# Two transformer layers on one core: seven PSUM banks as one pool, shared out by a table

## The edit

Seven banks (all but `psC`) become one tensor `psP`. Every user of a bank, of whatever kind, is a tenant of a table `TENANTS`: a slot at which it starts, a slot at which it is thought to be empty again (start plus a stay in `STAYS`, 2 to 4 slots, longer for F2), and its key. `banks_of` walks through the table and gives each tenant the bank whose planned end is the earliest. PE then waits, for every tenant, until the tenant before it in that bank is emptied. The table has 1,204 tenants, 180 of them dense. The order of the instructions stays as it was on all five queues; 1,072 of PE's instructions wait for another semaphore or another count. DVE's division of a context waits, in addition, for its own division before.

```diff
+POOL_BANKS = 7
+STAYS = {"S0": 2, "S1": 2, "E0": 2, "E1": 2, "context": 3, "channels": 3, "max": 3, "V": 3, "O": 3, "T2": 3, "F10": 3, "F11": 3, "F2": 2,
+         "ada": 3, "T1": 3, "QK": 4}
...
+def steps_of(phase, b):
+    if phase == "X":
+        for s in range(STEPS):
+            yield s - AHEAD, -3, STAYS["S0"], (0, b + 1, "S", s, "s_drained")
+            yield s, -2, STAYS["E0"], (0, b + 1, "E", s, "e_done")
...
+def feed_forward_starts(at, which, f1, step, f2, per):
+    slot = 0
+    for f in range(FC if which else 0):
+        slot = max(slot, f1[f])
+        yield slot, STAYS["F10" if not which[0] else "F11"] + step, (*which, "F1", f, "va"[which[0]])
+        slot = max(slot, f1[f] + step)
...
+def banks_of(tenants):
+    left, last, banks = [-Y_SLOTS] * POOL_BANKS, [None] * POOL_BANKS, []
+    for n, (_, end, _) in enumerate(tenants):
+        i = left.index(min(left))
+        banks.append((i, last[i]))
+        left[i], last[i] = end, n
+    return banks
...
-        psS = ps("psS", [P, 2, S])
-        psE = ps("psE", [P, 2, S])
         psC = ps("psC", [P, S])
-        psM = ps("psM", [P, S])
-        psD = ps("psD", [P, 2, S])
+        psP = ps("psP", [P, POOL_BANKS, S])
...
             def bank(l, b, kind, i):
...
-                if n >= 2:
-                    wait_emptied(pe, *BANKS[n - 2][:4])
-                return psD[:, n % 2, :]
+                if BANK_OF[n][1] is not None:
+                    wait_emptied(pe, *BANKS[BANK_OF[n][1]][:4])
+                return psP[:, BANK_OF[n][0], :]
...
             def scores0(b, s):
...
-                if n >= 2:
-                    pe.wait_ge(s_drained, n - 1)
-                if b and s < 2:
-                    pe.wait_ge(e_done, e_no(0, b, 0) - 1 + s)
-                pe.matmul(psS[:, n % 2, :], q6[0:ROWS, h, t * P:(t + 1) * P], k6[0:ROWS, h, :], start=True, stop=True).then_inc(s_filled, 1)
+                pe.matmul(bank(0, b, "S", s), q6[0:ROWS, h, t * P:(t + 1) * P], k6[0:ROWS, h, :], start=True, stop=True).then_inc(s_filled, 1)
...
             def turn(b, s):
-                n = e_no(0, b, s)
-                if n >= 2:
-                    pe.wait_ge(e_done, n - 1)
+                dst = bank(0, b, "E", s)
                 wait_shifted(pe, b, s)
...
             def divide_by_sums(l, b, g):
-                rows = psM[:, :].rearrange("p (t j e) -> p t j e", t=T, e=QW)
+                rows = bank_of(l, b, "context", g).rearrange("p (t j e) -> p t j e", t=T, e=QW)
                 dve.wait_ge(raw_turned, group_no(l, b, g) + 1)
...
+                if group_no(l, b, g):
+                    dve.wait_ge(ctx_normed, group_no(l, b, g))
```

More of the change, by code:

```diff
@@ L94 @@
 }
-def bank_starts():
[L99 to L119, removed]
@@ new lines, in tail_starts, with second_norm_starts @@
+def tail_starts(at):
+    for i in range(2 if at.late else 0):
+        yield at.late[2][i], STAYS["V"], (*at.late[:2], "V", i, "v")
+    if at.tail:
+        yield at.turn, STAYS["context"], (*at.tail, "context", NG - 1, "ctx_normed")
+        yield at.turn + 2, STAYS["channels"], (*at.tail, "channels", 1, "ctx_ready")
+        for i in range(2):
+            yield at.out[i], STAYS["O"], (*at.tail, "O", i, "v")
+def second_norm_starts(at):
+    for c in range(C if at.tail else 0):
+        yield at.t2, STAYS["T2"], (*at.tail, "T2", c, "a")
@@ new lines, in feed_forward_starts, with projection_starts @@
+def feed_forward_starts(at, which, f1, step, f2, per):
[4 more added lines that the diff above has]
+        slot = max(slot, f1[f] + step)
+    for i in range(2 if which else 0):
+        yield f2[i], second_slot(at, f2[i], 2 * FC - 1, per) - f2[i] + STAYS["F2"], (*which, "F2", i, "v")
+def projection_starts(at):
+    if at.pre:
+        if not at.pre[0] and at.ada is not None:
+            yield at.ada, STAYS["ada"], (*at.pre, "ada", 0, "a")
+        for c in range(C):
+            yield at.t1, STAYS["T1"], (*at.pre, "T1", c, "a")
+        for i in range(2 * C):
+            yield at.qk + i * at.qk_by, STAYS["QK"], (*at.pre, "QK", i, "v")
+        for i in range(2 if at.v else 0):
+            yield at.v[i], STAYS["V"], (*at.pre, "V", i, "v")
@@ new lines, in bank_starts @@
+def bank_starts():
+    begun = 0
+    for (phase, b), at in PLANS.items():
+        starts = list(steps_of(phase, b))
+        for turn, stream in enumerate((tail_starts(at), second_norm_starts(at), feed_forward_starts(at, at.ffn, at.f1, at.step, at.f2, at.per),
+                                       feed_forward_starts(at, at.early, at.g1, at.g_step, at.g2, at.g_per), projection_starts(at))):
+            slot = 0
+            for due, stays, key in stream:
+                slot = due if phase == "start" else max(slot, due)
+                starts.append((slot, turn, stays, key))
+        if (phase, b) == ("Y", 0):
+            starts = [(-1 if slot <= 2 and turn >= 0 else slot, turn, *rest) for slot, turn, *rest in starts]
@@ L120, in bank_starts @@
         starts.sort(key=lambda start: (math.ceil(start[0]), start[1]))
[L121 to L126, removed]
+        for slot, _, stays, key in starts:
+            yield begun + slot, begun + slot + stays, key
+        begun += Y_SLOTS
 def second_slot(at, start, n, per):
@@ L133, in second_slot @@
     return room[int(n / per)]
+def banks_of(tenants):
[5 more added lines that the diff above has]
+    return banks
+PHASES = [key for key in PLANS if key[0] in "XY"]
+TENANTS = list(bank_starts())
+BANKS = [key for _, _, key in TENANTS]
+BANK_OF = banks_of(TENANTS)
+BANK_NO = {key[:4]: n for n, key in enumerate(BANKS)}
 def place(l, b):
@@ L158, in emptied, with filled @@
     return sum(key[4] == BANKS[n][4] for key in BANKS[:n + 1])
+def filled(n):
+    return sum(len(key[4]) == 1 for key in BANKS[:n + 1])
 def tile_of(s):
@@ L317, in col @@
             return cols[:, at:at + 1]
[L319 to L326, removed]
         def out_rows(b):
@@ L747, in keep_turned @@
                     dst = hT2 if kind == "T2" else hT
-                    act.activation(dst[:, c, :], psD[:, n % 2, :], ACT.Identity, scale=scale, bias=shift).then_inc(drained_a, 1)
+                    act.activation(dst[:, c, :], psP[:, BANK_OF[n][0], :], ACT.Identity, scale=scale, bias=shift).then_inc(drained_a, 1)
             def keep_ada(b):
@@ L762, in keep_high @@
                 wait_bank(act, l, b, "QK", i)
-                act.activation(part[:, c, x, 0, :], psD[:, n % 2, :], ACT.Identity, bias=col(l, "bk" if x else "bq", c)).then_inc(high_ready, 1)
+                act.activation(part[:, c, x, 0, :], psP[:, BANK_OF[n][0], :], ACT.Identity, bias=col(l, "bk" if x else "bq", c)).then_inc(high_ready, 1)
             def gate0(b, f):
@@ L932, in inner @@
                 n = BANK_NO[l, b, "F1", f]
-                mm = pe.matmul(psD[:, n % 2, :], w1[:, c, f * P:(f + 1) * P], hT2[:, c, :], start=c == 0, stop=c == C - 1)
+                mm = pe.matmul(psP[:, BANK_OF[n][0], :], w1[:, c, f * P:(f + 1) * P], hT2[:, c, :], start=c == 0, stop=c == C - 1)
                 if c == C - 1:
@@ L1030, in turn_context @@
                 n = group_no(l, b, g)
-                dst = m_bank(ctx_normed, n + 1)
+                dst = bank(l, b, "context", g)
                 pe.wait_ge(raw_ready, n + 1)
```

105 lines of the change are left out of this document (49 added, 56 removed).

## The computation

```python
# layer 0
x = _ln(src) * (1.0 + scale) + shift          # scale, shift from the time step
scores = jnp.einsum('bhqd,bhkd->bhqk', q / math.sqrt(HEAD_DIM), k) + attention_bias
scores = jnp.where(src_mask, -jnp.inf, scores)
ctx = jnp.einsum('bhqk,bhkd->bhqd', softmax(scores), v)
x = x + (ctx @ Wo + bo)
x = x + _gelu2((_ln(x) * g2 + beta2) @ W1 + b1) @ W2 + b2
# layer 1: causal attention, exact gelu, and at the end
return x + g * (x2 - x)
```

## Where the time went without the edit

| | before |
|---|---|
| runs | 940.27, 939.19, 935.02 us; median 939.19 |
| span of the profiled execution, first to last instruction | 935.3 us |
| PE busy | 807.9 us (86%) |
| DVE, ACT, POOL busy | 582.9, 497.3, 435.7 us |
| mean granted TensorE clock | 0.948 |

### One profiled run, no edit

One profiled execution on the slowest core, in us unless ns is written; L12 is line 12 of the kernel. 1 busy time (PEld: TensorE's weight loads), 2 busy tenths in 40 slices (PEclk: granted clock), 3 DMA queues, 4 the chain that ended last, 5 costly groups with the idle time before them and its releaser, 6 DMA issues.

```text
span 935.3 us, 14634 instructions
## 1 busy us (share of the span) xinstructions
PE 807.9 (86%) x4860; PEld 489.1 (52%) x4860; DVE 582.9 (62%) x1662; ACT 497.3 (53%) x883; POOL 435.7 (47%) x445
## 2 busy tenths in 40 slices
PE   6798888899969998878998789998999898688978
PEld 2455556467533654555555345675656363434646
DVE  6689766765767663786657846667745654645121
ACT  1388876666603366768623456577732426065521
POOL 4789896854201546798102647397201122023220
PEclk8899999999978998989999999999999999898979
DMA  7897985345650136645911056456521126100000
GB/s 242 196 322 214 303 243 152 116 125 155 174 106 1 46 79 159 201 138 178 261 35 46 23 136 161 137 188 214 118 42 46 47 69 154 28 1 2 2 23 22
DMA packets 80062, 114.75 MB, mean 123 GB/s; under 512 B 7707, under 2 KB 43375, under 8 KB 79987
## 3 DMA queue, kind: packets, MB, share of 16 engines
q1 hardware_dynamic: 79987, 113.81, 43.6%
HBM read 86.33 MB, written 2.10 MB: 95 GB/s over the span
## 4 chain that ended last, share of the span: by engine, by line
PE 61%; DVE 15%; ACT 10%; issue 7%; POOL 3%; DMA 2%; SPq 2%; DVEq 0%; ACTq 0%; POOLq 0%
PE psD L933 11%; PE psD L945 11%; PE psE L967 7%; PE psC L980 5%; PE psS L959 4%; PE psC L1025 4%; PE psD L905 4%; PE psD L921 3%; ACT tiles L696 3%; ACT prob L705 3%; DVE tiles L1384 2%; PE psD L912 2%; PE psS L995 2%; DMA qk<-work 2%; DVE xh L1306 2%
## 5 line engine op out<-in xcount | busy, mean ns | idle before, releaser
L569 POOL TENSOR_TENSOR tiles<-tiles,mask_neg 128x512 f32<-128x512 f32 x256 | 298.5, 1196 | 69.8 <-DMA tiles<-in_fside_Bx16xSxS 57.6
L1384 DVE CUSTOM_DVE_ANT_0 tiles<-psS,tiles 128x512 f32<-128x512 f32 x256 | 173.3, 687 | 119.7 <-PE psS L959 104.8
L705 ACT ACTIVATE prob<-psE 128x512 f32<-128x512 f32 x256 | 151.0, 598 | 75.5 <-PE psE L967 67.1
L696 ACT ACTIVATE tiles<-tiles,rmax 128x512 f32<-128x512 f32 x224 | 162.2, 726 | 47.9 <-DVE rmax L1384 47.7
L967 PE MATMUL psE<-ident,tiles 128*128 128x128 f32 x1024 | 161.9, 282 | 14.5 <-ACT prob L705 13.5
L967 PEld LDWEIGHTS psE<-ident,tiles 128*128 128x128 f32 x1024 | 125.9, 144 | 64.7 <-ACT prob L705 35.4
L615 POOL TENSOR_SCALAR_AFFINE_SELECT prob<-prob 128x256 f32<-128x256 f32 x128 | 50.3, 417 | 192.5 <-ACT prob L717 192.5
L933 PE MATMUL psD<-hT,w 128*128 128x512 f32 x256 | 128.7, 626 | 10.1 <-DVE work L1350 7.0
L1399 DVE CUSTOM_DVE_ANT_0 junk<-psS,later 128x128 bf16<-128x128 f32 x192 | 82.5, 444 | 84.5 <-PE psS L995 84.0
L945 PE MATMUL psD<-w,work 128*128 128x256 f32 x512 | 130.7, 384 | 2.7 <-ACT hT L748 2.4
L959 PE MATMUL psS<-qk 96*128 96x512 bf16 x256 | 100.9, 396 | 26.4 <-DVE rmax L1384 20.4
(11 more groups left out here) (122 smaller groups left out, 1025.3 us busy)
## 6 DMA issues: line engine op xcount, KB each, us to landing
tiles<-in_fside_Bx16xSxS SPq DMA_DIRECT2D x256, 256.0 KB, 3.2
qk<-work SPq DMA_DIRECT2D x96, 256.0 KB, 5.2
w<-in_L_cond_W SPq DMA_DIRECT2D x12, 1024.0 KB, 5.5
res<-in_x SPq DMA_DIRECT2D x4, 512.0 KB, 5.6
out<-x SPq DMA_DIRECT2D x3, 512.0 KB, 3.0
mask_u<-in_mask_Bx1xSxS_bk SPq DMA_DIRECT2D x4, 256.0 KB, 4.6
qk<-mT SPq DMA_DIRECT2D x64, 3.0 KB
prob<-in_L_cond_W_ada SPq DMA_DIRECT2D x1, 512.0 KB
```

What stands on the lines that cost most here:

```text
L569: pool.tensor_tensor(tile(b, s), tile(b, s), mask_neg[:, tile_of(s)[1], :], ALU.add).then_inc(masked, 1)
L696: act.activation(tile(b, s), tile(b, s), ACT.Identity, scale=-1.0, bias=rmax[0][:, s:s + 1]).then_inc(shifted_a, 1)
L705: act.activation(prob0[:, part_no % 2, j, :, s % 2 * P:(s % 2 + 1) * P], psE[:, e_no(0, b, s) % 2, :].rearrange("p (k q) -> p k q", k=T), ...
L1384: dve.tensor_tensor_reduce(tile(b, s), psS[:, n % 2, :], tile(b, s), 1.0, -3e38, ALU.add, ALU.max, rmax[0][:, s:s + 1]).then_inc(s_drained, 1)
```

## Measured

Change in run time: -1.0%.

| | before | after |
|---|---|---|
| median of four runs each, us | 938.07 (935.02 to 940.27) | 927.20 (926.19 to 935.05) |
| ratio, 95% interval | | 0.9897 (0.9854 to 0.9940) |
| span of the profiled execution, us | 935.3 | 924.4 |
| PE busy / idle (span less busy), us | 807.9 / 127.4 | 795.4 / 129.0 |
| mean granted TensorE clock | 0.948 | 0.945 |

The account below looks back on a forecast made before the run. PE was taken as nearest the bound, busy 807.9 of 935.3 us, with 59.0 us of bank waits as ceiling. Gains of 20 less new waits of 10.5 give -9.5 from 939.2, rounded to 930 us; range 908 to 948.

Parts of the forecast that it names:

- The gains: PE's bank waits: turning of tiles 1, layer 0 scores 8, layer 1 scores and turned scores 5.5, feed-forward 5.5 us.
- The new waits: Steps taking banks that dense products held: 30 late places, 20.6 us by the old timeline, half taken as cost, 10.5.
- PE's idle time falls from 127 to about 117: Sign of being right, on TensorE over the profiled execution; idling as much as before would mean waits only moved.
- The scores' waits for maxima: Layer 0 scores waiting for DVE's maxima, 20.4 us before: less than 15 us was the sign of being right.
- the turns' waits for shifted tiles: Turns would wait for tiles that ACT has shifted, which they hardly did before (0.9 us).
- the stop at 502.72: Feed-forward's second products waited 2.36 us for a bank ACT empties; 1.30 would go, the turned scores then waiting.
- The turns: Turning of the tiles, 13.5 us idle for ACT's exponentials: ACT sets the rate of plain steps, so only 1 us gained.
- The turns' waits for exponentials stay near 13 us: Sign of being right, at the turning of the tiles: freed banks would hardly reduce these waits for ACT.
- DVE, ACT and POOL within 1%: Sign of being right: busy times of these three engines change by no more than 1%.
- No change: Rival: waits only move, gains of 10 us equal the new waits, 939 us; chance 0.17.
- Slower by dense drains: Rival: steps stop behind undrained dense products; 29 places at full price cancel the 20 us gain, 42 give 948; chance 0.23.
- Clock: Rival: scattered waits thin PE's work and lower its clock in two or three stretches, losing 7 to 10 us, 939; chance 0.04.

Follow-up runs that it names:

- The table without late waits: The change, with each bank thought empty when the profile of the kernel with dense stays 3 slots longer showed it emptied: 905.1 us, 0.9634 of the kernel before.
- a lead of four: Scores of layer 0 four steps ahead of turns, not three, with bank-emptying times measured on the long-stay kernel with that lead: 898.8 us, 0.9592 of the kernel before.
- seven tables: The change and six variants of its table, sharing six or seven banks at a lead of three: lateness 0.3 to 74.4 us, medians 905.1 to 980.3 us.

## Afterwards

### Why the prediction came out right

**The gains were mis-sized.** "Gains: 1 + 8 + 5.5 + 5.5 = 20". The table without late waits is 33.8 us below its before (938.9 to 905.1). That is not the change's own gain taken by itself, since its table differs in other places too, but the change's 10.9 and its 20.6 of lateness at full price give 31.5, near the same. So, by that line, freed banks win a half more than I took; no run has them without any new wait.

**The new waits were mis-sized too.** "I take half, 10.5": the end that I kept for the range, 20.6, is what the line gives, and the change lies 22.1 above the table with 0.3. In spans (924.4 and 904.3) the 20.1 are 13.1 of idle and 7.0 of busy time. The groups shown would have pleased me: there turns and scores idle 4.1 + 2.3 + 3.2 + 1.6 = 11.2 for dense products, near the 10 that I named. But each group names three releasers only, and over all places it is 18.0, most of the 20.6; the half that I took off was not there. Both errors are of 10 to 12 us and of opposite sign, so the net of -9.5 against -10.9 is luck in its size.

**"PE's idle time falls from 127 to about 117" failed.** It went to 129.0, and I had written that in this case waits only moved. They did move, to shifted tiles, and still 10.9 us were won, in time that the page counts as busy. The step that failed is the first: idle time as what an edit of waits can win. It leaves out what a stop hides under a product's modelled end. The scores' waits for maxima (2.8, under 15), the turns' waits for shifted tiles and the stop at 502.72 came as I had named them.

**The turns.** That ACT sets the rate of plain steps held: the score at 108.64 is the next after 107.54, 1.10 us, near the 1.09 of the earlier trace rows. "The turns' waits for exponentials stay near 13 us" did not: with the bank free they became waits for the shifted tile of the same engine. The size (1 us) rested on the rate, which was read rightly; the sign by which to see it was not.

**The feed-forward's wait** was worked out to 0.03 us, with its follower (1.03 at 497.50). **DVE, ACT and POOL within 1%** held for ACT and POOL; DVE's busy time fell by 1.8%. It is 581.5 in the faster table with measured times, so it isn't where the gain is; its cause stays open.

**The rivals.** No change: excluded by the interval. Slower by dense drains: the mechanism is real, at one slot less of stay or one bank less, but the change lies on the good side. Its point of decision, 20 us of lateness at full price, was too low, since the gain is above 30: on the line the break-even with 938 lies between 24 us (933.8) and 42 (945.7). Clock: 0.945 for 0.948 is no cause of the result. It matters at the far end, 0.936, where late waits of up to 3.5 us stand. The rule that I took from the Trainium skill, "TensorE: Matmul & The Clock Gate", section "A second HAM failure mode: psum-queue depth-cycling", by which cycling through banks with short idles makes the clock swing, is not borne out by seven banks in turn, which run at 0.953 with measured times. The other rule from the Trainium skill, "TensorE: Matmul & The Clock Gate", section "HAM oscillation — how this bites in real kernels", by which double-buffering PSUM brought another kernel nothing further, is not borne out here: -1.0% for the change, -3.7% with measured times, -4.1% with a lead of four besides.

**The range.** Its lower end is 1.7 below its own sum (939.2 - 29.5 is 909.7, and 908 was written); nothing hangs on it.

### What to carry to other kernels

A shared pool of banks is worth what its order of reuse makes of it: the same seven banks gave 905 and 980 us, with the kernel before at 938. Hold every new wait against a trace, add up how late it would be, and charge the sum in full, as seven tables of this kernel bear out; look also at which old waits stay. Then build the table from the times at which banks were really emptied, not from planned stays. And count the stops, not only the idle time: where short waits stand behind short products, a part of each is in the busy time.

### What was not expected of the hardware

That TensorE's busy time would fall by 12.5 us, and by 19.5 with measured times, at equal work: a 0.38 us product followed at once has its follower 0.22 us behind its start, so a stop behind one hides a part of itself, 0.16 us at 109.27 and 0.08 on average over the 192. And that shortening a plan by one slot, 30 late places becoming 59, costs 53 us, of which a part is the clock: the mean granted clock went from 0.945 to 0.936, and four turns from 0.60 to 1.11 us in such a stretch.
